# Transposing the exponentials on VectorE and through DRAM in place of DMA transposes, in a one-layer transformer kernel

### What is the reference?

```python
# x [4, 4096, 1024]; Q, K [16, 64, 1024]; VO [16, 1024, 1024]
xq = jnp.einsum('btd,hrd->bthr', x, Q)
xk = jnp.einsum('bud,hrd->buhr', x, K)
scores = jnp.einsum('bthr,buhr->bthu', xq, xk) / sqrt(dim)
attn = jax.nn.softmax(scores, axis=3)
att = jnp.einsum('bthu,bud,hde->bte', attn, x, VO)
x = _layernorm(x + att)

P = jnp.einsum('bsd,dr->bsr', x, U1)             # rank 256
H = jax.nn.gelu(jnp.einsum('bsr,rf->bsf', P, V1) + b1)
Q = jnp.einsum('bsf,fr->bsr', H, U2)
x = _layernorm(x + jnp.einsum('bsr,rd->bsd', Q, V2) + b2)
```

### What was edited?

Each half tile of exponentials (128 queries by 2048 keys) gets its own buffer. VectorE transposes it in blocks of 32 by 32 into `Et`. ScalarE's queue stores `Et` to DRAM (`et_d`), and SyncE's queue loads it into `ET` with four DMAs for each half, which move the blocks to their partitions. The transposition of the second half comes after the reduction of the next burst. LEAD becomes 10. The first projections are stored from SyncE's queue instead of GpSimd's, and the order of the prologue is different. The feed-forward input is loaded as rows and transposed on TensorE.

```diff
-LEAD = 11
+LEAD = 10
...
 # TensorE
                 def att_group(m, s):
                     gi = 8 * m + s
                     if s == 0:
-                        e.wait_ge(s_tr[0], 32 * (2 * m + 2))
-                        e.wait_ge(s_tr[1], 32 * (2 * m + 2))
+                        for half in range(2):
+                            for tt in range(NTT):
+                                e.wait_ge(s_sh[half][tt], 64 * (m + 1))
...
-                                      ET[m % 2].ap()[:, uc * 512:(uc + 1) * 512],
+            def et_chunk(hd, JJ):
+                return ET[hd % 2].ap().rearrange("p (ti J q) -> p ti J q", J=NUC, q=32)[
+                    :, :, JJ, :]
...
+                        if m == NM and s >= 3:
+                            for k in range(2 * (s - 3), 12 if s == 7 else 2 * (s - 2)):
+                                h1_tile(k)
...
 # ScalarE
+                def store_blocks(n, half):
+                    e.wait_ge(s_tb[half], n + 1)
+                    if n >= NTT:
+                        e.wait_ge(s_sh[half][n % NTT], 64 * (n // NTT))
+                    e.dma_start(et_d[half, n % NTT], Et[half].ap()[:, :]).then_inc(s_ts[half], 16)
...
+                    if half == 1:
+                        store_blocks(n, 0)
+                    elif n >= 1:
+                        store_blocks(n - 1, 1)
...
 # VectorE
+                def transpose_half(n, half):
+                    if n >= 1:
+                        e.wait_ge(s_ts[half], 16 * n)
+                    e.transpose(
+                        Et[half].ap().rearrange("p (j J q) -> p j J q", j=4, q=32),
+                        Es[half].ap().rearrange("p (J j k) -> p j J k", j=4, k=32)
+                    ).then_inc(s_tb[half], 1)
...
                     if half == 0:
                         if n >= 1:
                             norm(n - 1)
+                            transpose_half(n - 1, 1)
                     else:
...
+                        e.wait_ge(s_rs, n + 1)
+                        transpose_half(n, 0)
...
 # SyncE
-                        for hf in range(2):
-                            e.dma_start_transpose(
-                                ET[hd % 2].ap().rearrange("p (uc t) -> p uc t", uc=NUC)[
-                                    :, hf * 16:(hf + 1) * 16, tt * 128:(tt + 1) * 128],
-                                Es[n % 2].ap()[:, hf * 2048:(hf + 1) * 2048]
-                            ).then_inc(s_tr[n % 2], 16)
+                        for half in range(2):
+                            e.wait_ge(s_ts[half], 16 * (n + 1))
+                            rows = et_d[half, tt].rearrange("(i k) (j f) -> j k i f", i=4, j=4)
+                            for j in range(4):
+                                e.dma_start(
+                                    ET[hd % 2].ap()[32 * j:32 * (j + 1), :].rearrange(
+                                        "p (ti h f) -> p ti h f", ti=16, h=2)[
+                                        :, 4 * tt:4 * tt + 4, half, :],
+                                    rows[j]).then_inc(s_sh[half][tt], 16)
...
+                for t, n in proj_no.items():
+                    if n < n_early:
+                        e.dma_start(store(e, t), slot[n % NSL]).then_inc(s_sl[n % NSL], 16)
...
-                    e.dma_start_transpose(hT[b].rearrange("p (dc t) -> p dc t", dc=NDC),
-                                          hb_d[b * 512:(b + 1) * 512, :]).then_inc(s_hT[b], 16)
```

More of the change, by code:

```diff
@@ L50, in build_nc @@
     xq_d = nc.dram_tensor("xq_d", [NH // 2, 128, TQ], BF, kind="Internal").ap()
+    et_d = nc.dram_tensor("et_d", [2, NTT, 128, T // 2], BF, kind="Internal").ap()
     h1_d = nc.dram_tensor("h1_d", [TQ, D], F32, kind="Internal").ap()
@@ L60, in build_nc @@
         x_tok = stA.enter_context(nc.sbuf_tensor("x_tok", [128, NUC * D], BF))
-        order = []
-        order += [("x", j) for j in range(4)]
+        order = [("x", j) for j in range(4)] + [("k", 0), ("k", 1)]
         for pr in range(8):
-            order += [("k", pr), ("K", 0, pr)]
+            order += [("K", 0, pr)]
+            order += [("k", pr + 2)] if pr < 6 else []
         order += [("x", 4 + j) for j in range(4)]
-        order += [("K", 1, pr) for pr in range(8)]
         for pr in range(8):
-            order += [("q", pr), ("Q", 0, pr), ("Q", 1, pr)]
@@ L75, in build_nc @@
-        order += [("x", 8 + j) for j in range(4)]
+            order += [("K", 1, pr)]
+            order += [("q", (pr - 1) // 2)] if pr in (1, 3, 5) else []
         for pr in range(8):
[L77 to L85, removed]
@@ L86, in build_nc @@
-        order += [("Q", 3, pr) for pr in range(8)]
+            order += [("Q", 0, pr), ("Q", 1, pr)]
+            order += [("q", pr + 3)] if pr < 5 else []
+            order += [("x", 8 + pr - 4)] if pr >= 4 else []
+        for pr in range(8):
+            order += [("K", 2, pr), ("x", 12 + pr), ("Q", 2, pr)]
+        rest = [("K", i, pr) for pr in range(1, 8) for i in range(3, 8)]
+        rest += [("Q", 3, pr) for pr in range(8)]
+        fill = [("K", 3, 0), ("K", 4, 0)] + rest[:2]
+        order += [fill[0], ("x", 20), ("x", 21), fill[1], ("x", 22), ("x", 23),
+                  fill[2], ("x", 24), ("x", 25), ("K", 5, 0), ("x", 26), ("x", 27),
+                  fill[3], ("x", 28), ("x", 29), ("K", 6, 0), ("x", 30), ("x", 31)]
@@ L88, in build_nc @@
+        rest = rest[2:]
+        order += [rest[0], rest[5], ("K", 7, 0)]
+        rest = rest[1:5] + rest[6:]
+        n_early = len([t for t in order if t[0] in "KQ"])
         late = []
-        for j, t in enumerate(order[n_early:]):
-            if j >= 6 and (j - 6) % 3 == 0 and (j - 6) // 3 < LEAD:
-                late.append(("B", (j - 6) // 3))
+        for j, t in enumerate(rest):
+            if j >= 5 and (j - 5) % 3 == 0 and (j - 5) // 3 < LEAD:
+                late.append(("B", (j - 5) // 3))
@@ L92, in build_nc @@
             late.append(t)
-        order = order[:n_early] + late
+        order = order + late
         tile_no = {t: n for n, t in enumerate(t for t in order if t[0] in "kqx")}
@@ L98, in build_nc, with stored, store @@
         NXT = 5
+        def stored(e, n):
+            if n < n_early:
+                e.wait_ge(s_sl[n % NSL], 16 * (n // NSL + 1))
+            else:
+                first = n_early + (n % NSL - n_early) % NSL
+                e.wait_ge(s_sw[n % NSL], 16 * ((n - first) // NSL + 1))
+        def store(e, t):
+            n, (kind, i, pr) = proj_no[t], t
+            e.wait_ge(s_pje, n + 1)
+            if kind == "K":
+                dst = xk_d[pr, i // 4, :, (i % 4) * 512:(i % 4 + 1) * 512]
+            else:
+                dst = xq_d[pr, :, i * 512:(i + 1) * 512]
+            return dst
         def last_use(i):
@@ L112, in build_nc @@
         s_sl = [sem(f"s_sl{i}") for i in range(NSL)]
+        s_sw = [sem(f"s_sw{i}") for i in range(NSL)]
         s_hld = [sem("s_hld0"), sem("s_hld1")]
@@ L124, in build_nc @@
         s_rz = sem("s_rz")
-        s_tr = [sem("s_tr0"), sem("s_tr1")]
+        s_tb = [sem("s_tb0"), sem("s_tb1")]
+        s_ts = [sem("s_ts0"), sem("s_ts1")]
+        s_sh = [[sem(f"s_sh{k}{tt}") for tt in range(NTT)] for k in range(2)]
+        s_hrw = [sem(f"s_hrw{b}") for b in range(3)]
+        s_htp = sem("s_htp")
+        s_hte = sem("s_hte")
         s_attg = sem("s_attg")
@@ L142, in build_nc @@
         s_hbst = sem("s_hbst")
-        s_w = [sem(n) for n in ("s_wU1", "s_wV1a", "s_wV1b", "s_wU2a", "s_wU2b", "s_wV2")]
+        s_w = [sem(n) for n in ("s_wU1", "s_wV1a", "s_wV1b", "s_wU2a", "s_wU2b", "s_wU2c",
+                                 "s_wU2d", "s_wV2")]
         s_b1 = sem("s_b1")
         s_b2 = sem("s_b2")
-        s_hT = [sem(f"s_hT{b}") for b in range(NB)]
         s_hrl = [sem("s_hrl0"), sem("s_hrl1")]
@@ L168, in build_nc @@
             ET = [sb("ET0", [128, NUC * TB], BF), sb("ET1", [128, NUC * TB], BF)]
-            Es = [sb("Es0", [128, T], BF), sb("Es1", [128, T], BF)]
+            Es = [sb("Es0", [128, T // 2], BF), sb("Es1", [128, T // 2], BF)]
+            Et = [sb("Et0", [128, T // 2], BF), sb("Et1", [128, T // 2], BF)]
             xkh = [sb("xkh0", [128, T // 2], BF), sb("xkh1", [128, T // 2], BF)]
@@ L188, in build_nc @@
             nmr = sb("nmr", [128, 4], F32)
-            U2sb = [Es[0], Es[1]]
+            U2sb = [Es[0], Es[1], Et[0], Et[1]]
             U1sb, V2sb = xkh[0], xkh[1]
@@ L199, in build_nc @@
             V1b = x_tok.ap()[:, 0:4096]
-            h1b3 = ET[1].ap()[:, 12288:16384]
+            h1row = [vo_sb[:, 0:4096], vo_sb[:, 4096:8192], pT[0].ap()[:, :],
+                     ET[1].ap()[:, 12288:16384]]
+            h1b3 = h1row[3]
             hres = [x_tok.ap()[:, 4096:4096 + 8192].bitcast(F32),
@@ L236, in pv_no @@
                 if kind == "u1":
-                    return (0, 2, 4, 14)[b] + i
-                return (6, 16, 24, 32)[b] + i
+                    return (0, 2, 8, 18)[b] + i
+                if kind == "t3":
```

(148 more changed lines are left out.)

### What did one profiled run look like?

One profiled execution on the slowest core, in us unless ns is written; L12 is line 12 of the kernel. 1 busy time (PEld: TensorE's weight loads), 2 busy tenths in 40 slices (PEclk: granted clock), 3 DMA queues, 4 the chain that ended last, 5 costly groups with the idle time before them and its releaser, 6 DMA issues.

```text
span 5232.1 us, 62387 instructions; the slowest of 8 cores (5218.0 to 5232.1 us)
## 1 busy us (share of the span) xinstructions
PE 5105.6 (98%) x24320; PEld 2186.0 (42%) x24320; DVE 2350.8 (45%) x2844; ACT 1242.6 (24%) x1462; POOL 257.7 (5%) x343
## 2 busy tenths in 40 slices
PE   5899999999999999999999999999999999999998
PEld 2434444444444444444444444444444444444443
DVE  1444444444454444444454444444454444444424
ACT  1222222222222222222222222222222222222215
POOL 2200000000000000000000000000000000000022
PEclk8999999999999999999999999999999999999999
DMA  7355556555665566556656665566557655665582
GB/s 125 87 115 99 91 86 99 100 90 90 100 120 105 88 101 100 89 90 99 99 110 103 100 101 88 91 97 99 93 95 127 100 89 89 98 99 92 85 136 81
DMA packets 1262319, 516.34 MB, mean 99 GB/s; under 512 B 1090640, under 2 KB 1235024, under 8 KB 1262032
## 3 DMA queue, kind: packets, MB, share of 16 engines
q1 hardware_dynamic: 1106512, 331.43, 35.5%
q0 software_dynamic: 150336, 165.18, 21.7%
q10 hardware_dynamic: 5184, 15.73, 0.9%
HBM read 361.25 MB, written 30.41 MB: 75 GB/s over the span
## 4 chain that ended last, share of the span: by engine, by line
PE 95%; DMA 1%; DVE 1%; ACT 1%; issue 1%; another core or an unknown queue 1%; POOL 0%; SPq 0%; ACTq 0%; DVEq 0%; POOLq 0%
PE pa L306 68%; PE pv L328 17%; PE ps_sc L286 5%; PE pa L359 2%; PE pv L359 2%; PE pa L437 1%; PE ps_sc L419 1%; DMA hb_d<-h1b 1%; PE ps_sc L347 0%; DMA ET<-Es 0%; ACT ET L480 0%; DVE nm L558 0%; DMA x_tok<-h_d 0%; PE pv L399 0%
## 5 line engine op out<-in xcount | busy, mean ns | idle before, releaser
L306 PE MATMUL pa<-ET,x_tok 128*128 128x512 bf16 x16384 | 3630.6, 380 | 1.0 <-DVE att L583 1.0
L306 PEld LDWEIGHTS pa<-ET,x_tok 128*128 128x128 bf16 x16384 | 1563.0, 98 | 2034.5 <-issue 223.0
L558 DVE TENSOR_REDUCE nm<-ps_sc 128x1 f32<-128x2048 f32 x512 | 1167.8, 2281 | 13.6 <-PE ps_sc L286 13.4
L598 DVE CAST pT<-pa 128x512 bf16<-128x512 f32 x512 | 354.3, 692 | 1815.3 <-PE pa L306 1815.3
L328 PE MATMUL pv<-vo_sb,pT 128*128 128x512 bf16 x4032 | 952.5, 379 | 0.0
L496 ACT ACTIVATE Es<-ps_sc,nm 128x2048 bf16<-128x2048 f32 x256 | 503.6, 1967 | 1723.4 <-DVE nm L558 1705.9
L617 DVE SCALAR_TENSOR_TENSOR att<-pv,rz,att 128x512 f32<-128x512 f32 x512 | 384.4, 751 | 553.7 <-PE pv L328 553.6
L328 PEld LDWEIGHTS pv<-vo_sb,pT 128*128 128x128 bf16 x4032 | 394.5, 98 | 475.7
L493 ACT ACTIVATE f<-nm,nM 128x1 f32<-128x1 f32 x256 | 75.5, 295 | 1929.8 <-DVE nM L566 1929.8
L496 ACT ACTIVATE Es<-ps_sc,nM 128x2048 bf16<-128x2048 f32 x256 | 498.9, 1949 | 0.1
L286 PE MATMUL ps_sc<-xkh,xqh 64*128 64x512 bf16 x2048 | 311.1, 382 | 22.0 <-ACT Es L496 22.0
(11 more groups left out here) (78 smaller groups left out, 860.6 us busy)
## 6 DMA issues: line engine op xcount, KB each, us to landing
vo_sb<-vo POOLq DMA_DIRECT2D x126, 1024.0 KB, 13.3
xkh<-xk_d SPq DMA_DIRECT2D x128, 256.0 KB, 7.4
x_tok<-x POOLq DMA_DIRECT2D x8, 1024.0 KB, 49.3
xk_d<-att POOLq DMA_DIRECT2D x64, 128.0 KB, 2.8
xqh<-xq_d SPq DMA_DIRECT2D x128, 64.0 KB, 8.2
ET<-Es SPq DMA_TRANSPOSE x512, 5.1
h_d<-att ACTq DMA_DIRECT2D x12, 512.0 KB, 6.6
att<-x ACTq DMA_DIRECT2D x12, 512.0 KB, 3.6
```

What stands on the lines that cost most here:

```text
L306: mm = e.matmul(pa[gi % 2].ap()[:, 0:512], x_tok.ap()[:, uc * D + s * 128:uc * D + (s + 1) * 128], ET[m % 2].ap()[:, uc * 512:(uc + 1) * 512],
L558: e.tensor_reduce(st(nm[half], n), ps_sc.ap()[:, :], axis=mybir.AxisListType.X, op=ALU.max, negate=True).then_inc(s_mx, 1)
L598: e.tensor_copy(pT[m % 2].ap()[:, s * 512:(s + 1) * 512], pa[gi % 2].ap()[:, 0:512]).then_inc(s_pTe, 1)
```

### How fast was the old version?

| what | value |
|---|---|
| lowest time of the kernel before | 5229.63 us |
| the profiled execution, its own time | 5233.63 us |
| span of its slowest core | 5232.1 us (cores: 5218.0 to 5232.1) |
| granted clock, mean of the cores | 0.991 to 0.993 |
| PE busy | 5105.6 us, 98% |
| VectorE busy | 2350.8 us, 45% |
| ScalarE busy | 1242.6 us, 24% |
| DMA transposes `ET<-Es` | 512, 5.1 us from issue to landing |
| share of the chain that ended last | PE 95% |

### What happened to the run time?

Change in run time: +11.1%.

The changed kernel is slower: the ratio of its time to that of the kernel before is 1.1108, with a 95% interval of 1.1031 to 1.1185. Its lowest time is 5752.93 us against 5228.55 us, and the profiled execution took 5812.58 us (span 5811.0 us on core 7) against 5233.63 us.

A forecast was written before the change was run, and what follows sets the result against it. The prediction took TensorE to bound the kernel in the 64 units. It added 380 us of waits to 5230 us and took off 50 us for prologue and tail: 5560 us, range 5350 to 5760 us.

The forecast's parts named there:

- TensorE bounds the units, and the change counts only through waits: In the 64 units: 9.28 us per step without a gap, about 4750 us for 512 steps; TensorE's matmuls there stay unchanged.
- The transposition ends 4.0 us before the group is due: Unit's last half tile: VectorE's transposition, estimated at 2.2 us, ends 5.3 us into the last step.
- Store and four loads take 6.3 us at the least, likely 10 us: After that transposition: 512 KB store, 2.7 to 6.6 us, then four 128 KB loads; TensorE waits at least 2.3 us per unit.
- 63 waits of 6 us, 380 us: At each unit's first attention group TensorE likely waits 6 us for the last half tile, 380 us in all.
- The prologue gives back 40 us: TensorE idles 52 us of its first 100; storing from another queue and the new order may give back 40 us.
- The tail gives back 10 us: At the kernel's end, the change perhaps gives back 10 us.
- The forecast's other end, 5180 us with no wait at all: In the units, store and loads overlap so well that no wait is left: 5180 us; within 2% had chance 0.13.

### Why was the prediction wrong in size, though not in direction?

The forecast was 5560 us with a range of 5350 to 5760 us, from 5230 us + 380 us of waits - 50 us; the profiled execution took 5812.58 us, and the ratio of the times is 1.1108 (1.1031 to 1.1185). The main cause of the slowdown is the way of the last half tile of exponentials of each unit: a transposition on VectorE, then a store to DRAM, then four loads from there. TensorE's first attention group of a unit waits for it, and it now ends too late: on the slowest core 63 such waits sum to 508.1 us, and the lower clock behind each wait costs 127.2 us more in the same groups. Together these are 635.3 us, more than the slowdown of 578.9 us; the prologue gave 55.4 us back. The proof is that the unchanged new path, started one step (9.3 us) earlier against its use, took 5244.98 us instead of 5752.93 us or more, with 47.4 us of waits left.

Two terms of the sum failed, by the same amount: the wait per unit was taken as 6 us, where the slowest core has 8.1 us (128 us too little), and the lower clock behind each wait was taken as nothing, where it costs 127.2 us. Together they are the 255 us by which the forecast fell short of the profiled execution; the errors of the smaller terms below nearly cancel.

- **TensorE bounds the units, and the change counts only through waits: right but for the clock (below).** With the path started two steps earlier (LEAD 12), VectorE busy for 351 of 500 us and half as much data again through the DMA engines (784 MB instead of 516 MB) TensorE was busy in 500.00 of 500 us.
- **The transposition ends 4.0 us before the group is due: right.** It measured 2.31 us for 2.2 estimated, and ended 4.0 us before.
- **Store and four loads take 6.3 us at the least, likely 10 us: near the mean core, too short for the slowest.** The mean of the eight cores waits 6.5 us per unit, so by this its path takes 10.5 us; on the slowest core it is 12.1 us. With the VO load of that moment held back, the group of the unit looked at began 8.0 us after the transposition's end, so 4.0 us late. In a unit of the changed kernel it was 14.9 us, because the store took 4.38 us and the last load 8.82 us instead of 3.08 us. In the 12 us around them (2586 to 2598 us) these loads shared the DMA engines with a VO load (2 MB read, 1 MB written) that the end of the same step releases and that took 58.9% of the engines' time. Holding that load back took 107 of 433 us of waits away in the mean of cores 4 to 7, so it is the smaller part of them. The Trainium skill, "DMA: Bandwidth & Descriptors", section "Queues, rings and completion order", says that each DMA engine takes turns between the queues that have work; that agrees with 3.08 us beside no VO load and 8.82 us beside one.
- **63 waits of 6 us, 380 us: the first step that failed.** The mean core has 408.3 us, close to it. But the time is that of the slowest core, and the cores differ from 359.4 to 508.1 us, 8.1 us per wait on the slowest. It is not always the same core: core 7 took 5811.0 us in the profiled execution and 5654.6 us in another one.
- **The clock behind the waits: left out of the sum, without a reason; the second step that failed.** It cost 127.2 us on core 7, 2.0 us per wait. A group of 32 matmuls behind a wait took 8.34 to 10.00 us instead of 7.08 us. The cost hangs on the number of the waits and hardly on their length: with the VO load held back core 7's waits fell from 508.1 to 323.2 us, and the groups stayed at 3759.8 us. The trace of the kernel before already had it behind its longest wait of 10.2 us:

```profile
321.55 1.03 PE L286 MATMUL ps_sc<-xkh,xqh 64*128 64x512 bf16 x4 [10.20 <-ACT Es L496]
322.51 8.69 PE L306 MATMUL pa<-ET,x_tok 128*128 128x512 bf16 x32
```

- **The prologue gives back 40 us: a little low.** The first attention matmul started 55.4 us earlier.
- **The tail gives back 10 us: wrong.** It became 10.1 us longer. TensorE now does 7.4 us of transposes there (5.0 + 2.4 us) and waits 5.3 us for the rows that it reads back from DRAM, and the DMA transposes that went had kept it waiting for nothing.

The sum with measured terms is 5232.1 + 508.1 + 127.2 - 55.4 + 10.1 - 11.1 = 5811.0 us. The last term belongs to the stretch of the attention groups: 14.9 us less of the bursts' waits for exponentials (7.1 us instead of 22.0 us), and 3.8 us more that are not traced.

Two other explanations fall. The lower LEAD alone did no harm: the kernel before with LEAD 10 took 5230.08 us beside 5230.91 us. The new work alone did next to none: with LEAD 12 the kernel took 5237.92 us beside 5240.12 us, a time that has the prologue's gain in it, and with LEAD 11 core 4, whose waits for the loads sum to 11.6 us, took 4772.2 us from its first to its last attention matmul, where the kernel before took 4753.2 us. That leaves about 7 us for the new work.

The forecast's other end, 5180 us with no wait at all, was not reached either. With LEAD 12 no group waits for the loads, and the cores at full clock took 5211.0 us in the mean.

What stays open: why the waits differ so much between cores (359 to 508 us) and between executions when all run the same program; what makes the waits of cores 4 to 7 5.2 us long in the mean with the VO load held back, when the path alone explains about 4 us; and about 13 us of the 35 us by which the kernel with LEAD 12 is slower than the changed kernel's time less its waits and lost clock.

### What carries over to other kernels?

When a transfer is replaced by one of several hops, count the hops of the last piece against the moment at which it is needed, and size the lead in whole steps by that; a change of one step (9.3 us) here was worth about 500 us. The median time to landing says little of a transfer that always meets the same large one: look at the chain around one wait. For a wait of TensorE that recurs, add the slow matmuls behind it (here 2 us for each wait, long or short among 3.4 to 13.4 us), and for a program on eight cores take the slowest core, not the typical one.

### What did the runs show of the hardware?

- Behind a wait of 7.55 us 32 matmuls took 9.71 us, behind one of 1.21 us 7.07 us as always. The 29 waits of up to 1.64 us on one core cost only themselves. Above that the length hardly mattered: a wait of 3.36 us made the group behind it 9.95 us long, one of 13.39 us 9.15 us.
- A moving operand of 16 pieces of 32 columns, 2 KB apart, ran as fast as one of 512 columns in a row: 379 ns in the median of both, and 500 us of groups, bursts and VO matmuls without a gap.
- VectorE's transposition of 128x2048 bf16 in blocks of 32x32 took 2.31 us, as long as the maximum over as many f32 elements (2.28 us).
